# Edge pass of the third network: products by destination last in TensorE's turn, attention terms copied between the message products

## Chip, cores and metric

The kernel runs on one core of a Trainium2 chip. The metric is the device time of one execution in microseconds (us). The core's engines run beside one another and meet at semaphores: TensorE (PE, matrix products), VectorE (DVE), ScalarE (ACT), GpSimd (POOL, here the issuer of gathers) and SyncE (SP, here the issuer of loads and stores).

## What is computed

Four graph networks run one after the other on 3125 nodes and 103125 edges, sorted by destination, each followed by a residual and a layer norm. The change lies in the edge pass of the third network. In that pass two things are computed for each edge. The first is the third network's message and its sum by destination:

```python
h = _silu(edge_scalars @ W_fc1 / sqrt(10));  w = h @ W_fc2 / sqrt(100)
w00, w11, w01, w10 = ...                       # 32 columns each
m00 = w00 * x0e * sh0                          # x0e, x1e: rows of the source nodes
m11 = w11 * einsum('euc,ec->eu', x1e, sh1) / SQ3
m01 = w01[:, :, None] * x0e[:, :, None] * sh1[:, None, :]
m10 = w10[:, :, None] * x1e * sh0[:, :, None]
sums = segment_sum(concatenate([m00, m11, m01, m10]), edge_dst)
```

The second belongs to the fourth network and depends on the edge's time alone, so it is done beside the first: the time encoding and its attention terms, 8 numbers for each edge.

```python
tw = relu(layer_norm(edge_time[:, None] @ ta_w1 + ta_b1))
tw = clip(tanh(tw @ ta_w2 + ta_b2), -3, 3)
a_edge = ((tw @ W_edge).reshape(-1, HEADS, C) * att_edge).sum(-1)     # for both attention layers
```

## The kernel before

Nodes are cut into 25 buckets of 128, edges into 806 tiles of 128. An item is a tile with a bucket; a tile on a bucket boundary stands in two items. There are 832 items (padding included), handled in 52 turns of 16; a turn has four steps, each for a quad of 4 items. So the pass has 208 steps. Each engine runs its own program over the same steps. `group_step` (line 336) goes through an engine's list `parts` of pairs (function, lag): in step s a part with lag n handles quad s - n. The order in the list is the order of the instructions in the engine's queue, and nothing reorders them.

TensorE in step s: `hidden` (L960) of quad s, the first layer of the edge weights; `tw_first` (L1004) of quad s, the first layer of the time encoding, into the PSUM bank `tw1_ps`; `edge_w` (L969) of s - 1; `tw_second` (L1011) of s - 1; `by_dest` (L986) of s - 3, the messages times the one-hot columns, which sums them by destination; `tw_third` (L1022) of s - 2, the attention terms, written into the first 32 columns of the same bank `tw1_ps`.

VectorE in step s: `tw_copy` (L1758) of s - 3, which takes the attention terms out of `tw1_ps` into `ae_ring`; `tw_relu` (L1750) of s, which reads `tw1_ps`; `messages_and_sums` (L1735 ff.), which is `messages` of s - 2 (L1691 to L1711: the products dot, t01, m00, the reduction, m10, m01, m11) and the addition of the sums of s - 4 (L1718); `heads` (L1576), the one-hot columns of s. Where the four items of a quad have one bucket, TensorE accumulates them in one place and DVE adds once. At a bucket boundary it adds each item by itself (`add_tile`, L1725), at the four places `between(0)` to `between(3)` in the messages.

So `tw1_ps` goes round: product of quad s, relu of s, attention terms of s - 2, their copy, product of s + 1. The semaphores `tw1`, `tw_relu`, `tw3`, `tw_copied` order this.

ScalarE has the silu (L1252), the copy and scaling of the edge weights (L1264, L1268) and the tanh (L1274). GpSimd gathers the source rows of each item, one indirect DMA each (L586), into a ring of 16 items, and waits for the messages of the quad that had the slot. SyncE loads for each step the edge features (L479; one DMA, or four where a bucket boundary lies in the quad) and then the times (L502), and once in a turn it stores `ae_ring` when the four copies are in it (L509); the copy of the next turn's first quad waits for that store (`ae_out`).

Of the kernel before, what the change touches and what calls it, by code (L numbers as in the profile page):

```python
# [31 lines left out]
ALU = mybir.AluOpType  # L32
# [40 lines left out]
GROUP = 4  # L73
# [29 lines left out]
def gnn_kernel(nc, io, out):  # L103
    with ExitStack() as ctx:
# [5 lines left out]
        def S(name):  # L110

            if name not in sems:
                sems[name] = ctx.enter_context(nc.semaphore(name))
            return sems[name]
# [88 lines left out]
        def cut(a, k):  # L203
            return a.rearrange("p (a b) -> p a b", b=k)
# [43 lines left out]
        ae_ring = G[2][:, IPAD + 4 * TW_COLS:IPAD + 4 * TW_COLS + RING * 8]  # L248
        taln_kept = G[5][:, CSPLIT:CSPLIT + D]
        tw1_ps, tw2_ps = ps[:, 2 * 512:3 * 512], ps[:, 3 * 512:4 * 512]  # L250
# [85 lines left out]
        def group_step(i, g, parts, first=False):  # L336

            for part, lag in parts:
                if g >= lag:
                    part(i, i * QUADS + (g - lag), g - lag)  # L340
                elif not first:
                    part(i - 1, i * QUADS + (g - lag), g - lag + QUADS)
# [358 lines left out]
        def _(pe):  # L701
# [93 lines left out]
            def count_edges():  # L795


                for k in range(CBLOCKS):
                    pe.matmul(packed_sum[:, k * P:(k + 1) * P], zeros[:], zeros[:], start=True, stop=False,
                              skip_group_check=True)  # L800
                with pe.Fori(0, TURNS) as i:
                    for u in range(RING):
                        c = u % CRING
                        if c == 0:
                            _, buckets = nc.values_load_multi_w_load_instructions(
                                bk_row[0:1, bass.ds(i * RING + u, CRING)], engines=(mybir.EngineType.PE,), min_val=0,
                                max_val=BUCKETS - 1)

                        pe.wait_ge(S("count_zeroed"), buckets[c] + 1)
                        pe.wait_ge(S("count_ready"), i * RING + (u + 1))  # L810
                        for k in range(CBLOCKS):
                            last = pe.matmul(packed_sum[:, k * P:(k + 1) * P],  # L812
                                             src_hot[:, c * CW + k * P:c * CW + (k + 1) * P],
                                             dst_hot[:, c * P:(c + 1) * P], start=False, stop=False,
                                             skip_group_check=True)
                        last.then_inc(S("count_done"), 1)
# [180 lines left out]
            def tw_first(i, k, g, begin=False):  # L997

                pe.wait_ge(S(f"tw_in{g % 2}"), i * (16 * QUADS // 2) + 16 * (g // 2 + 1))

                pe.wait_ge(S("tw_copied"), k + 1)
                if begin and k:
                    pe.wait_ge(S("tw_relu"), k)
                pe.matmul(tw1_ps, tw1_w[:], tw_ring[:, g % 2 * TW_COLS:(g % 2 + 1) * TW_COLS], start=True,  # L1004
                          stop=True).then_inc(S("tw1"), 1)
# [8 lines left out]
            def tw_third(i, k, g, later=3):  # L1014
                pe.wait_ge(S("tw_tanh"), k + 2)
                if later < 3:
                    pe.wait_ge(S("tw_copied"), k + 3)

                pe.wait_ge(S("tw_relu"), k + later)
                for j in range(GROUP):  # L1020
                    a = g % 2 * TW_COLS + j * P
                    last = pe.matmul(tw1_ps[:, j * 8:(j + 1) * 8], tw_th[:, a:a + P], attw[:], start=True, stop=True,  # L1022
                                     skip_group_check=True)
                last.then_inc(S("tw3"), 1)
# [5 lines left out]
            pe.sem_inc(S("tw1"), 2)  # L1030
            pe.sem_inc(S("tw2"), 2)
            pe.sem_inc(S("tw3"), 2)
            parts = [(hidden, 0), (lambda i, k, g: tw_first(i, k, g, True), 0), (edge_w, 1), (tw_second, 1), (by_dest, 3),
                     (tw_third, 2)]
            for g in range(QUADS):
                group_step(0, g, parts, first=True)
            parts[1] = (tw_first, 0)
            with pe.Fori(1, TURNS) as i:
                for g in range(QUADS):
                    group_step(i, g, parts)  # L1040
            parts[-1] = (lambda i, k, g: tw_third(i, k, g, 2 if g == 2 else 1), 2)
            for g in range(3):
                group_step(TURNS, g, [x for x in parts if x[1] > g])

# [328 lines left out]
        def _(dve):  # L1373
            vec = nc.vector
            count = [0]

            def link(ins):

                count[0] += 1
                ins.then_inc(S("dve_link"), 1)  # L1380
                dve.wait_ge(S("dve_link"), count[0])
# [287 lines left out]
            item_columns(shT, 1)  # L1669
            link(vec.memset(sums, 0.0))  # L1670

            def messages(i, k, g, between=lambda j: None):
                row = cut(rows[:, g * GROUP * P:(g + 1) * GROUP * P], P)
                y0, y1 = row[:, :, 0:MUL], row[:, :, MUL:P].rearrange("p j (c u) -> p j c u", u=MUL)
                wt = cut(w_ring[:, (g % 2) * 512:(g % 2 + 1) * 512], P)
                w00, w10, w11, w01 = (wt[:, :, a * MUL:(a + 1) * MUL] for a in range(4))
                msg = cut(msg_ring[:, (g % 2) * GROUP * 256:(g % 2 + 1) * GROUP * 256], 256)
                m00, m11 = msg[:, :, 0:MUL], msg[:, :, MUL:2 * MUL]
                m01, m10 = (msg[:, :, a:a + 3 * MUL].rearrange("p j (c u) -> p j c u", u=MUL) for a in (64, 160))
                t01 = cut(mul_tmp[:, 0:GROUP * MUL], MUL)  # L1680
                dot = mul_tmp[:, GROUP * MUL:GROUP * 4 * MUL]
                d = cut(dot_sum, MUL)
                sh = cut(shT[:, bass.ds(k * (4 * GROUP), 4 * GROUP)], 4)
                sh1 = sh[:, :, 1:4].unsqueeze(3).to_broadcast([P, GROUP, 3, MUL])

                def vectors(a):

                    return a.unsqueeze(2).to_broadcast([P, GROUP, 3, MUL])

                dve.wait_ge(S(f"row_in{g}"), i * (16 * GROUP) + 16 * GROUP)  # L1690
                vec.tensor_tensor(dot.rearrange("p (j c u) -> p j c u", c=3, u=MUL), y1, sh1,  # L1691
                                  ALU.mult).then_inc(S("prod"), 1)
                between(0)

                dve.wait_ge(S("w_copied"), k + 3)
                dve.wait_ge(S("msg"), k + 2)
                vec.tensor_tensor(t01, w01, y0, ALU.mult).then_inc(S("prod"), 1)
                between(1)

                dve.wait_ge(S("sums_ps"), k + 1)  # L1700
                vec.tensor_tensor(m00, y0, w00, ALU.mult)
                dve.wait_ge(S("prod"), k * 3 + 1)
                vec.tensor_reduce(d, dot.rearrange("p (j c u) -> p j u c", c=3, u=MUL), AX,  # L1703
                                  ALU.add).then_inc(S("prod"), 1)
                between(2)
                vec.tensor_tensor(m10, y1, vectors(w10), ALU.mult)
                between(3)
                dve.wait_ge(S("prod"), k * 3 + 2)
                vec.tensor_tensor(m01, vectors(t01), sh1, ALU.mult)
                dve.wait_ge(S("prod"), k * 3 + 3)  # L1710
                vec.tensor_tensor(m11, d, w11, ALU.mult).then_inc(S("msg"), 1)  # L1711
# [23 lines left out]
            def messages_and_sums(i, k, g):  # L1735
                one_bucket = dve.value_load(quad_row[0:1, bass.ds(k - 2, 1)], min_val=0, max_val=BUCKETS)  # L1736
                with dve.If(one_bucket > 0):
                    messages(i, k, g)
                    add_together(k - 2, g, one_bucket)
                with dve.Else():  # L1740
                    messages(i, k, g, between=lambda j: add_tile(k - 2, g, j))
# [8 lines left out]
                vec.tensor_scalar(tw_act[:, g % 2 * TW_COLS:(g % 2 + 1) * TW_COLS], tw1_ps, 0.0, None,  # L1750
                                  ALU.max).then_inc(S("tw_relu"), 1)

            def tw_copy(i, k, g):
                dve.wait_ge(S("tw3"), k + 3)
                if g == 0:

                    dve.wait_ge(S("ae_out"), i * 16 + 16)
                vec.tensor_copy(ae_ring[:, g * GROUP * 8:(g + 1) * GROUP * 8],  # L1758
                                tw1_ps[:, 0:GROUP * 8]).then_inc(S("tw_copied"), 1)

            dve.sem_inc(S("msg"), 2)
            dve.sem_inc(S("summed"), 2 * GROUP)
            dve.sem_inc(S("tw_copied"), 3)
            parts = [(tw_copy, 3), (tw_relu, 0), (messages, 2), (add_up, 4), (heads, 0)]
            full = [(tw_copy, 3), (tw_relu, 0), (messages_and_sums, 2), (heads, 0)]
            for g in range(QUADS):
                group_step(0, g, parts if g < 4 else full, first=True)
            with dve.Fori(1, TURNS) as i:
# [290 lines left out]
```

## Time and profile before

| | |
|---|---|
| median of 3 runs | 5575.39 us (5567.2 to 5576.82) |
| the profiled execution's own time | 5563.0 us |
| its span | 5561.2 us |
| PE busy | 3591.6 us (65%) |
| DVE busy | 3060.8 us (55%) |
| POOL busy | 2846.2 us (51%) |
| ACT busy | 965.7 us (17%) |

The page's slices of 139 us each show the stages; the pass in question lies in slices 11 to 20:

```
PE   0566679999799999999775520266665550166655
DVE  4777730111377777777638970544445991544444
POOL 2000024100277777777306777777761777777771
PEclk9777789999899999999876655566666665556666
```

A digit is the busy share of a slice in tenths; PEclk is the clock that TensorE was granted, in tenths of full speed. How a timeline row reads: start, duration, engine, line, operation, what it writes and reads, shapes, how many instructions are merged, and in brackets how long the engine stood before it and what released it.

### The profile page before, as it was taken

The numbers are of one execution on the slowest core, as the hardware profiler recorded it, in microseconds if no ns is written. First come the engines' busy times: TensorE is split into PE (matmuls) and PEld (weight loads), VectorE is DVE, ScalarE is ACT, GpSimd is POOL, SyncE is SP. The second block draws the span as 40 slices with busy tenths as digits, with TensorE's granted clock in tenths as the row PEclk, the third lists the DMA queues.
The fourth block names the chain that finished last, engine by engine and source line by source line (L and its number), as shares of the span: only waits on it lengthen the run. The fifth ranks groups of instructions, "written<-read, shape, count | busy, mean of one in ns | idle before, by whom it ended". The sixth has DMA issues, their size and how long they took to land.

```text
span 5561.2 us, 96014 instructions
## 1 busy us (share of the span) xinstructions
PE 3591.6 (65%) x22609; PEld 2752.2 (49%) x22610; DVE 3060.8 (55%) x7001; ACT 965.7 (17%) x1878; POOL 2846.2 (51%) x2908
## 2 busy tenths in 40 slices
PE   0566679999799999999775520266665550166655
PEld 0455544555466666776555520255554550155554
DVE  4777730111377777777638970544445991544444
ACT  0233320010144444444212200000001210000001
POOL 2000024100277777777306777777761777777771
PEclk9777789999899999999876655566666665556666
DMA  2200011100122222222104562556661553566661
GB/s 55 26 0 0 0 30 52 30 1 1 67 70 68 67 69 69 69 71 67 30 27 98 107 176 59 149 164 193 192 182 41 108 110 91 154 165 193 193 184 55
DMA packets 562066, 484.60 MB, mean 87 GB/s; under 512 B 192481, under 2 KB 468841, under 8 KB 559260
## 3 DMA queue, kind: packets, MB, share of 16 engines
q0 software_dynamic: 86864, 172.48, 12.9%
q1 hardware_dynamic: 395884, 172.96, 11.8%
q10 hardware_dynamic: 79200, 137.73, 8.0%
q8 instruction: 55, 0.90, 0.1%
q14 instruction: 63, 0.52, 0.0%
HBM read 337.28 MB, written 145.62 MB: 87 GB/s over the span
## 4 chain that ended last, share of the span: by engine, by line
PE 33%; POOL 21%; issue 18%; DVE 14%; DVEq 5%; DMA 3%; ACT 2%; SPq 1%; ACTq 0%; POOLq 0%; PEldq 0%
POOL mem L586 19%; PE ps L822 9%; PE ps L780 6%; PE ps L812 5%; PE ps L706 2%; DVE rings L1576 2%; DVE mem L1703 2%; DVEq L1736 2%; PE ps L1004 1%; DVE rings L1504 1%; POOL gat L586 1%; DVE rings L1591 1%; PE ps L735 1%; PE ps L729 1%; PE ps L986 1%
## 5 line engine op out<-in xcount | busy, mean ns | idle before, releaser
L586 POOL DMA_INDIRECT mem<-tab,srcI x1616 | 1645.0, 1018 | 854.2 <-issue 486.5
L780 PE MATMUL ps<-rings 128*128 128x128 f32 x3328 | 772.0, 404 | 449.3 <-DVE rings L1591 381.2
L586 POOL DMA_INDIRECT rings<-tab,srcI x832 | 860.4, 1034 | 383.7 <-issue 239.5
L780 PEld LDWEIGHTS ps<-rings 128*128 128x128 f32 x3328 | 661.6, 295 | 559.7 <-issue 559.7
L1576 DVE TENSOR_TENSOR rings<-iota,dloc 128x512 f32<-128x512 f32 x624 | 429.4, 689 | 646.4 <-PE ps L780 627.3
L812 PE MATMUL ps<-rings,mem 128*128 128x128 bf16 x4160 | 366.9, 261 | 230.7 <-DVE rings L1504 182.4
L822 PE MATMUL ps<-mem 128*128 128x512 fp8e4 (+1 forms) x2450 | 485.3, 361 | 24.4 <-ACT mem L1199 15.5
L812 PEld LDWEIGHTS ps<-rings,mem 128*128 128x128 bf16 x4160 | 319.5, 120 | 278.2 <-DVE rings L1504 278.0
L608 POOL CAST mem<-mem 128x208 bf16<-128x208 f32 (+2 forms) x54 | 23.9, 443 | 760.5 <-issue 611.6
L986 PE MATMUL ps<-mem,rings 128*128 128x256 f32 x1664 | 408.0, 390 | 0.7 <-DVE mem L1718 0.7
L986 PEld LDWEIGHTS ps<-mem,rings 128*128 128x128 f32 x1664 | 330.0, 198 | 147.5 <-issue 111.6
L1502 DVE TENSOR_SCALAR mem<-mem 128x640 bf16<-128x640 f16 x832 | 319.7, 384 | 129.4 <-PE ps L812 127.4
L822 PEld LDWEIGHTS ps<-mem 128*128 128x128 bf16 x2450 | 227.3, 99 | 277.9 <-issue 21.7
L1144 ACT ACTIVATE mem<-mem 128x512 f32<-128x512 f32 (+1 forms) x63 | 35.1, 580 | 1761.3 <-DVE mem L1608 1761.3
L1591 DVE TENSOR_TENSOR rings<-rings,mem 128x512 f32<-128x512 f32 x416 | 287.2, 691 | 48.7 <-DMA rings<-rows_d 48.5
L1076 PE MATMUL ps<-mem 128*128 128x100 bf16 x3276 | 265.3, 272 | 72.4 <-DVE mem L1836 72.4
L748 PE MATMUL ps<-weights,small 128*4 128x128 f32 (+1 forms) x7 | 2.6, 374 | 471.2 <-DVE small L1798 471.2
L1076 PEld LDWEIGHTS ps<-mem 128*128 128x128 bf16 x3276 | 251.1, 136 | 89.0 <-issue 68.9
L1504 DVE TENSOR_SCALAR rings<-mem,dloc 128x128 bf16<-128x128 f16 x832 | 257.5, 309 | 0.0
L969 PE MATMUL ps<-weights,mem 100*128 100x128 f32 x1664 | 256.1, 300 | 0.0
L1264 ACT ACTIVATE mem<-ps,mem 128x64 f32<-128x64 f32 x832 | 192.8, 314 | 350.5 <-PE ps L969 336.8
L969 PEld LDWEIGHTS ps<-weights,mem 100*128 100x128 f32 x1664 | 214.4, 202 | 51.1 <-issue 50.9
(304 smaller groups left out, 5200.6 us busy)
## 6 DMA issues: line engine op xcount, KB each, us to landing
rows_d<-mem SPq DMA_DIRECT2D x404, 256.0 KB
rings<-rows_d ACTq DMA_DIRECT2D x376, 256.0 KB
mem<-tab,srcI POOLq DMA_INDIRECT x1616
mem<-ea_d SPq DMA_DIRECT2D x188, 90.0 KB
rings<-tab,srcI POOLq DMA_INDIRECT x832
rings<-rows_d ACTq DMA_DIRECT2D x160, 64.0 KB
run<-mem ACTq DMA_DIRECT2D x4, 1612.0 KB, 6.6
mem<-seg_d ACTq DMA_DIRECT2D x2, 3224.0 KB, 11.4
```

The lines of the kernel that those rows point to most:

```text
L586: pool.indirect_dma_start(dst, None, table, bass.IndirectOffsetOnAxis(index, 0)).then_inc(S(sem), 16)
L780: return pe.matmul(ps[:, bass.ds(place, P)], hot[:, u * P:(u + 1) * P], rows[:, u * P:(u + 1) * P], start=False, stop=False, skip_group_ch ...
L812: last = pe.matmul(packed_sum[:, k * P:(k + 1) * P], src_hot[:, c * CW + k * P:c * CW + (k + 1) * P], dst_hot[:, c * P:(c + 1) * P], start ...
L822: pe.matmul(ps[:, a:b], parts16[part][:, k * P:(k + 1) * P], counts[:, k, a:b], start=(part == 0 and k == 0), stop=False, skip_group_check ...
L969: last = pe.matmul(ps[:, 512 + j * P:512 + (j + 1) * P], hid_ring[:, ((g % 2) * GROUP + j) * P:((g % 2) * GROUP + j + 1) * P], w["wfc2"][0 ...
L986: last = pe.matmul(ps[:, o:o + 256], hot[:, u * P:(u + 1) * P], msg_ring[:, m:m + 256], start=(j == 0 or not together), stop=(j == GROUP - ...
L1076: last = pe.matmul(z_candidates(j, j + 1), zhotT[:, (s * ZR + j) * P:(s * ZR + j + 1) * P], ztab[:, part * 100:(part + 1) * 100], start=(p ...
L1264: nc.scalar.activation(dst[:, 0:2 * MUL], src[:, 0:2 * MUL], ACT.Copy, scale=shT[:, bass.ds(k * (4 * GROUP) + 4 * j, 1)])
L1502: vec.tensor_scalar(src_hot[:, c * CW:(c + 1) * CW], node_iota16, src_col[:, bass.ds(i * RING + u, 1)], None, ALU.is_equal)
L1504: vec.tensor_scalar(dst_hot[:, c * P:(c + 1) * P], node_iota16[:, 0:P], dloc[:, bass.ds(i * RING + u, 1)], src_weight[:, bass.ds(i * RING ...
L1576: return vec.tensor_tensor(cut(hot[:, g * GROUP * P:(g + 1) * GROUP * P], P), iota[:].unsqueeze(1).to_broadcast([P, GROUP, P]), wide(dloc[ ...
L1591: vec.tensor_tensor(cut(group, C), cut(group, C), wide(pT[:, bass.ds(k * (4 * GROUP), 4 * GROUP)], C), ALU.mult).then_inc(S("item_ready"), 1)
```

## The change

On TensorE `by_dest` and `tw_third` change places in `parts`, so the products by destination (of quad s - 3) come last in the step and the attention terms (of s - 2) come right behind `tw_second`. The last turn's entry is renumbered with it. On VectorE `tw_copy` is taken out of the lists, where it stood at the head of a step with lag 3, and is called within `messages`, behind the product m10, which itself moves ahead of `between(2)`. It has the lag of the messages then, 2: the terms of quad s - 2 are copied in step s instead of step s + 1. Its two waits (`tw3`, and for the first quad of a turn `ae_out`) go with it. At a boundary quad, the third and the fourth addition (`between(2)`, `between(3)`) now stand side by side behind it. No instruction is added or dropped.

```diff
--- before.py
+++ after.py
@@ -1030,15 +1030,15 @@
             pe.sem_inc(S("tw1"), 2)
             pe.sem_inc(S("tw2"), 2)
             pe.sem_inc(S("tw3"), 2)
-            parts = [(hidden, 0), (lambda i, k, g: tw_first(i, k, g, True), 0), (edge_w, 1), (tw_second, 1), (by_dest, 3),
-                     (tw_third, 2)]
+            parts = [(hidden, 0), (lambda i, k, g: tw_first(i, k, g, True), 0), (edge_w, 1), (tw_second, 1),
+                     (tw_third, 2), (by_dest, 3)]
             for g in range(QUADS):
                 group_step(0, g, parts, first=True)
             parts[1] = (tw_first, 0)
             with pe.Fori(1, TURNS) as i:
                 for g in range(QUADS):
                     group_step(i, g, parts)
-            parts[-1] = (lambda i, k, g: tw_third(i, k, g, 2 if g == 2 else 1), 2)
+            parts[-2] = (lambda i, k, g: tw_third(i, k, g, 2 if g == 2 else 1), 2)
             for g in range(3):
                 group_step(TURNS, g, [x for x in parts if x[1] > g])
 
@@ -1669,6 +1669,14 @@
             item_columns(shT, 1)
             link(vec.memset(sums, 0.0))
 
+            def tw_copy(i, k, g):
+                dve.wait_ge(S("tw3"), k + 3)
+                if g == 0:
+
+                    dve.wait_ge(S("ae_out"), i * 16 + 16)
+                vec.tensor_copy(ae_ring[:, g * GROUP * 8:(g + 1) * GROUP * 8],
+                                tw1_ps[:, 0:GROUP * 8]).then_inc(S("tw_copied"), 1)
+
             def messages(i, k, g, between=lambda j: None):
                 row = cut(rows[:, g * GROUP * P:(g + 1) * GROUP * P], P)
                 y0, y1 = row[:, :, 0:MUL], row[:, :, MUL:P].rearrange("p j (c u) -> p j c u", u=MUL)
@@ -1702,8 +1710,9 @@
                 dve.wait_ge(S("prod"), k * 3 + 1)
                 vec.tensor_reduce(d, dot.rearrange("p (j c u) -> p j u c", c=3, u=MUL), AX,
                                   ALU.add).then_inc(S("prod"), 1)
+                vec.tensor_tensor(m10, y1, vectors(w10), ALU.mult)
+                tw_copy(i, k, g)
                 between(2)
-                vec.tensor_tensor(m10, y1, vectors(w10), ALU.mult)
                 between(3)
                 dve.wait_ge(S("prod"), k * 3 + 2)
                 vec.tensor_tensor(m01, vectors(t01), sh1, ALU.mult)
@@ -1750,19 +1759,11 @@
                 vec.tensor_scalar(tw_act[:, g % 2 * TW_COLS:(g % 2 + 1) * TW_COLS], tw1_ps, 0.0, None,
                                   ALU.max).then_inc(S("tw_relu"), 1)
 
-            def tw_copy(i, k, g):
-                dve.wait_ge(S("tw3"), k + 3)
-                if g == 0:
-
-                    dve.wait_ge(S("ae_out"), i * 16 + 16)
-                vec.tensor_copy(ae_ring[:, g * GROUP * 8:(g + 1) * GROUP * 8],
-                                tw1_ps[:, 0:GROUP * 8]).then_inc(S("tw_copied"), 1)
-
             dve.sem_inc(S("msg"), 2)
             dve.sem_inc(S("summed"), 2 * GROUP)
             dve.sem_inc(S("tw_copied"), 3)
-            parts = [(tw_copy, 3), (tw_relu, 0), (messages, 2), (add_up, 4), (heads, 0)]
-            full = [(tw_copy, 3), (tw_relu, 0), (messages_and_sums, 2), (heads, 0)]
+            parts = [(tw_relu, 0), (messages, 2), (add_up, 4), (heads, 0)]
+            full = [(tw_relu, 0), (messages_and_sums, 2), (heads, 0)]
             for g in range(QUADS):
                 group_step(0, g, parts if g < 4 else full, first=True)
             with dve.Fori(1, TURNS) as i:
```

## Rows read from the trace of the kernel before

**Rows 1.** Stretches: length, then PE, PEld, DVE, ACT, POOL busy, PEclk, DMA share, GB/s

```profile
1530.00:2700.00 1170.00, 1073.69 (x5636) 814.96 (x5635) 904.62 (x2276) 480.27 (x1412) 833.80 (x806) 0.95 0.24 69
...
2073.00:2077.00 4.00, 3.69 (x11) 2.46 (x12) 3.10 (x9) 1.19 (x5) 3.08 (x4) 0.60 0.18 49
```

**Rows 2.** Waits from 1491 to 2718 us: us in total, times, longest

```profile
DVE mem L1750 <- PE ps L1004: 136.6, 208, 3.4
...
PE ps L1004 <- DVE mem L1758: 85.0, 143, 2.9
```

**Rows 3.** Timeline of an ordinary step, TensorE's rows

```profile
2033.76 0.37 PE L1004 MATMUL ps<-mem,tw_w 27*128 27x512 bf16 x1 [0.22 <-DVE mem L1758]
...
2034.06 1.16 PE L969 MATMUL ps<-weights,mem 100*128 100x128 f32 x8
...
2035.05 1.02 PE L1011 MATMUL ps<-mem,weights 128*128 128x512 f32 x2
...
2035.91 1.89 PE L986 MATMUL ps<-mem,rings 128*128 128x256 f32 x8
...
2037.64 0.95 PE L1022 MATMUL ps<-attw,mem 128*128 128x8 f32 x8
...
2038.45 0.40 PE L960 MATMUL ps<-mem,hid_w 90*100 90x512 bf16 x1
...
2038.90 0.38 PE L1004 MATMUL ps<-mem,tw_w 27*128 27x512 bf16 x1
```

**Rows 4.** The same step, rows of DVE

```profile
2034.16 0.69 DVE L1750 TENSOR_SCALAR mem<-ps 128x512 f32<-128x512 f32 x1 [0.56 <-PE ps L1004]
...
2037.05 0.56 DVE L1709 TENSOR_TENSOR mem<-mem 128x384 f32<-128x384 f32 x1
...
2038.65 0.19 DVE L1758 COPY mem<-ps 128x32 f32<-128x32 f32 x1
...
2039.41 0.69 DVE L1750 TENSOR_SCALAR mem<-ps 128x512 f32<-128x512 f32 x1 [0.57 <-PE ps L1004]
```

**Rows 5.** Timeline of a boundary step and the step behind it

```profile
2066.04 0.69 DVE L1750 TENSOR_SCALAR mem<-ps 128x512 f32<-128x512 f32 x1 [0.65 <-PE ps L1004]
...
2070.72 0.55 DVE L1706 TENSOR_TENSOR mem<-rings,mem 128x384 f32<-128x384 f32 x1
...
2073.31 0.37 PE L1004 MATMUL ps<-mem,tw_w 27*128 27x512 bf16 x1 [2.68 <-DVE mem L1758]
...
2073.61 1.90 PE L969 MATMUL ps<-weights,mem 100*128 100x128 f32 x8
2073.72 0.69 DVE L1750 TENSOR_SCALAR mem<-ps 128x512 f32<-128x512 f32 x1 [0.55 <-PE ps L1004]
...
2080.29 0.37 PE L1004 MATMUL ps<-mem,tw_w 27*128 27x512 bf16 x1 [0.22 <-DVE mem L1758]
```

**Rows 6.** Groups of instructions from 1491 to 2718 us: busy, mean ns, idle before

```profile
L586 POOL DMA_INDIRECT rings<-tab,srcI x832 | 860.4, 1034 | 383.7 <-issue 239.5 <-DVE mem L1711 111.0 <-DMA tab<-mem 33.2
...
L1725 DVE TENSOR_TENSOR mem<-mem,ps 128x256 f32 x80 | 33.7, 421 | 20.7 <-issue 18.0
```

**Rows 7.** Timeline, rows of POOL: a gather at the start and one in the steady part

```profile
1492.59 0.94 POOL L586 DMA_INDIRECT rings<-tab,srcI  x1 [0.30 <-issue]
...
2037.09 1.34 POOL L586 DMA_INDIRECT rings<-tab,srcI  x1 [0.30 <-issue]
```

**Rows 8.** Timeline: SP's four loads for a boundary quad and TensorE behind them

```profile
2120.25 7.59 SPq L479 DMA_DIRECT2D mem<-ea_d  x4
...
2122.71 0.37 PE L1004 MATMUL ps<-mem,tw_w 27*128 27x512 bf16 x1 [0.23 <-issue]
...
2128.11 0.81 SPq L502 DMA_DIRECT2D mem<-tw_d  x1
...
2130.42 0.38 PE L1004 MATMUL ps<-mem,tw_w 27*128 27x512 bf16 x1 [2.62 <-DMA mem<-tw_d]
```

## Prediction

> **What bounds the kernel now.** I read the page's slices first: the edge pass of the third network is the stretch in which DVE, PE, ACT and POOL are all busy together, and only there does the change act. The table of stretches then gives it: from 1530 to 2700 us PE is busy 1073.69 of 1170 us at a granted clock of 0.95, DVE 904.62, POOL 833.80 [rows 1]. No engine is idle enough to be ignored, so shares of busy time decide nothing; the waits do. The list of waits shows a ring of two engines: DVE waits 136.6 us in 208 steps for TensorE's `tw_first` product (L1004), and TensorE waits 85.0 us in 143 steps before that same product for DVE's copy of the attention terms (L1758) [rows 2]. One step handles a group of four tiles ("quad"); there are 208.
>
> The timeline of one ordinary step shows the ring. `tw_first` of step s may overwrite the PSUM bank only when `tw_copy` has emptied it; `tw_relu` then reads it. On DVE copy and relu stand side by side, so between them DVE has nothing to do but sit out TensorE's product: copy at 2038.65, relu at 2039.41, 0.57 us of it idle [rows 4]. TensorE in turn has just finished `hidden` and waits for the copy. From 2080.29 to 2122.71 eight ordinary steps pass in 42.42 us, 5.30 us each [rows 5, 8].
>
> About every 8.67 steps (208 over 24 bucket boundaries) comes a quad with tiles of two buckets; its sums are added tile by tile (80 adds of L1725, so 20 such steps [rows 6], all of the pattern that follows). DVE's step is then 7.68 us (relu 2066.04 to relu 2073.72), TensorE stands 2.68 us before `tw_first`, and right behind it the granted clock is 0.60, a mixture of its two levels 1.2 and 2.4 GHz, so that the next step takes 6.98 us (2073.31 to 2080.29) although TensorE waits for nobody [rows 1, 5]. The pair costs 14.75 us where two ordinary steps cost 10.60: 4.15 us more.
>
> POOL issues 832 gathers, the second at 1492.59 us: 860.4 us busy, 239.5 us of issue time, 111.0 us waiting for a free ring slot, 1210.9 us together [rows 6, 7]. One gather is 1.034 + 0.30 us, four are 5.34 us. So POOL is hardly faster than an ordinary step; it has air only because boundary steps are long. The 1210.9 us are 5.82 per step.
>
> **The change, part by part.** No instruction is added or removed; 208 copies of 0.18 us move on DVE, and on TensorE 8 matmuls of `tw_third` trade places with 8 of `by_dest`.
>
> (1) TensorE's step. Start to start in an ordinary step [rows 3]: `tw_first` 0.30, `edge_w` 0.99, `tw_second` 0.86, `by_dest` 1.73, `tw_third` 0.81, `hidden` 0.45 up to the next `tw_first`. Sum 5.14, and the 0.45 contains a wait for the copy (2038.65 + 0.19 is 0.06 before the product). With the copy long done, `hidden` should take what `tw_first`, a product of the same 512 columns, takes: 0.30. That gives 4.99; the bounds are 4.99 and 5.14, and I take 4.99 because the copy's end is so close to the product's start.
>
> (2) DVE's step. From relu to the end of the fourth product (start of L1709) 2.89 us, the copy 0.18, from L1709 to where the copy stood 1.60 [rows 4]: 4.67 us, against 5.25 now. The 0.57 us go because relu no longer follows the copy whose consequence it needs.
>
> (3) Does the copy find its products there? `tw_third` now starts right behind `tw_second`, 2.15 us after `tw_first`, and takes 0.95: 3.10. The copy is due at 0.40 + 2.89 = 3.29 [rows 3, 4]. It fits by 0.2 us. If it did not, DVE would stand in the middle of its messages, with the rest of the quad's products, the sums and the one-hot columns queued behind it. `tw_third` waits for relu of the same step, done at 0.40 + 0.69 = 1.09, due 2.15: fits. The next `tw_first` is due 4.99 and the copy done at 3.47: fits with 1.5 us. So the ring is cut, and TensorE's wait (0 to 0.3) and half of DVE's (4.99 - 4.67 = 0.32 stays) are gone. `by_dest` ends 0.8 us later than now, but DVE adds its sums one step later; it costs nothing, and its cover, that step's distance, isn't thin.
>
> (4) Boundary steps. DVE's step loses the 0.57 us too; the copy lands after the fourth product, now 4.68 us after relu (2066.04 to 2070.72), less the add moved behind (0.34), plus the product (0.46): 4.8 us [rows 5]. The last two adds then stand together without a product between them to cover their register loads; I bound that at 0 to 0.6 us and take 0.3, so the step is 7.4. TensorE: `tw_first` due 4.6 after relu, copy done at 5.0: 0.4 idle. `tw_third` due 7.25, but relu of the next step, which it needs, ends at 7.4 + 0.7 = 8.1: 0.9 idle. So 2.68 us in one piece become 1.3 in two. Whether the clock still falls is open: it fell behind 2.68 us [rows 5] and not behind 0.23 us [rows 8]; 0.4 and 0.9 lie between. Bounds 0 and 1.7 us (6.98 - 5.30); I take 0.4, nearer the small waits.
>
> (5) SP's queue. A boundary quad needs four feature loads, 7.59 us, and the `tw` load stands behind them: issued 2128.11, product only at 2130.42 after 2.62 us of waiting, here not hidden behind a boundary step of DVE [rows 8]. From the first feature load to the product 10.2 us; two steps of 4.99 give 10.0, so this is on edge at each boundary: 0 to 1.5 us, I take 0.5. The store of terms also stands behind these loads, and the copy of the next turn's first quad waits for it. The copy is now a step earlier, so this cover shrinks by 5.3 us. For the quarter of boundaries that fall in the last slot of a turn, loads, `tw` load, store and about 2.3 us to land (the `tw` load's 2128.11 to 2130.42) make 12 us after `hidden`, where the copy is due at 8.5: up to 3.4 us. Averaged 0 to 1.2 us per boundary; I take 0.7.
>
> Ring of PE and DVE per boundary period: 8.67 x 4.99 = 43.3, + 1.3 + 0.4 + 0.5 + 0.7 = 46.2 us, against 50.4 now (1210.9 / 24).
>
> (6) POOL per period: 8.67 x 5.34 = 46.3 us. It doesn't change and now **is the bound**, level with the ring. Its waits can fall from 111.0 us to the one before the first message, about 7: at most 104 us. Bounds for one gather: the first ones, with DVE idle, take 0.94 [rows 7], so 4.97 per quad; with DVE at work the mean is 1.034, and the long ones start under a DVE product of two SBUF operands (2037.09, 1.34 us, under L1709 at 2037.05) [rows 4, 7]. DVE keeps all these products and does them in less time, so I take 1.034.
>
> By the Trainium skill, page "SBUF — State Buffer" (practical consequences under its single rule), a VectorE instruction with two SBUF inputs contends with a GpSimd instruction that reads SBUF, and whichever starts second is blocked fully. The long gather under L1709 agrees. It speaks against the change: by it a faster DVE keeps POOL at 5.34 and POOL ends at 46.3; without it POOL would be at 43.1 and the ring alone the bound, (50.4 - 46.2) x 24 = 101 us instead of 90.
>
> **Sum.** Two chains level at 46.2 and 46.3 hinder each other now and then, so I don't book all 104 us: 12 to 15 us are kept as remaining waits. Gain 90 us. The profiled run is 5563.0 us, span 5561.2; the median of the three timed is 5575.4, 12.4 above. So 5473 for a profiled run, **5485** for the median.
>
> **The rivals.** (A) Gathers get shorter, as they meet other DVE instructions, and the SP waits don't occur: ring 8.67 x 4.99 + 1.7 = 45.0, gain (50.45 - 45.0) x 24 = 131: 5444. For it: 0.94 is the commonest duration. Against: mean 1.034 over 832. (B) The clock still falls at each boundary and SP's stalls are at their bounds: 43.3 + 1.3 + 1.7 + 1.5 + 0.6 = 48.4, gain 48: 5527. For it: it falls at a boundary now. Against: half the standing time, in two pieces. (C) Slower: TensorE's many small waits (POOL-bound steps leave 0.35 us in each) pull the clock to 1.2 GHz for long. Where it is low now, `edge_w` takes 1.90 instead of 1.16 us [rows 3, 5]; a whole step, 4.99 x 1.90 / 1.16, would take 3.2 us more, and up to 5.0 if all doubles; I take 4.7. It decides from 90 / 4.7 = 19 such steps on; with 30 the time is 5626. Against it: 0.3 us per step is what TensorE waits now, and the clock holds between boundaries. (D) The change doesn't do what it says: the 0.2 us of (3) is missing, DVE stands in mid-step for `tw_third` and TensorE then for relu, so that 5.30 is only changed for another 5.30 and the boundaries lose what SP costs: 5575. Against: rows 3 and 4 leave room on both sides.
>
> **How the numbers follow.** Forecast (POOL and ring level, 5455 to 5515) 0.60; A 0.12, B 0.17, C 0.05, D 0.06. The range takes in A and B: 5440 to 5530. A difference of 0.2% (11 us) is about what a measurement of this kernel can tell from none: faster 0.88, same 0.06, slower 0.06.
>
> **What would show it.** Right: the wait of L1750 for L1004 falls under 70 us, that of L1004 for the copy nearly to zero, PE's ordinary step near 5.0 wherever rows are there; DVE's first product (L1691) begins to wait for the gathers' DMA; POOL's wait for L1711 falls below 30 us while its mean gather stays near 1.03; the stretch of gathers is about 1120 us. Wrong: a DVE wait at the copy in ordinary steps (D), a granted clock under 0.95 in the stage (B, C), gathers under 1.0 us (A), or a first product that never waits (the ring is the bound and POOL isn't).

## The result, and the profile after

| | before | after |
|---|---|---|
| median of 4 runs each | 5571.3 us (5566.79 to 5576.82) | 5475.83 us (5471.56 to 5481.53) |
| ratio | | 0.9835, 95% interval 0.9823 to 0.9847 |
| the profiled execution's own time | 5563.0 us | 5479.1 us |
| its span | 5561.2 us | 5477.3 us |
| stretch of the gathers | 1210.9 us | 1122.5 us |

Faster by 95 us; 5485 was predicted. The stretch of the gathers is that of the group of L586: busy time and idle time without the 33.2 us ahead of the first gather. It is 88.4 us shorter, and the profiled span 83.9, so the gain lies in the pass that was changed. In the new kernel DVE's copy is L1677, its relu L1759, the first message product L1699, the products m10 and m01 L1713 and L1718, the last message product L1720, the adds L1727 and (tile by tile) L1734. Groups of instructions after, columns as in [rows 6]:

```profile
L586 POOL DMA_INDIRECT rings<-tab,srcI x832 | 853.5, 1026 | 302.2 <-issue 247.4 <-DMA tab<-mem 33.2 <-DVE mem L1720 21.6
...
L1699 DVE TENSOR_TENSOR mem<-rings,mem 128x384 f32<-128x384 f32 x208 | 116.1, 558 | 71.5 <-issue 62.4 <-DMA rings<-tab,srcI 9.0
```

The waits from 1491 to 2640 us, as in [rows 2]:

```profile
DVE mem L1759 <- PE ps L1004: 86.8, 176, 3.3
...
POOL rings L586 <- DVE mem L1720: 21.6, 19, 7.4
PE ps L1004 <- DMA mem<-tw_d: 17.3, 8, 5.3
...
DVE mem L1677 <- DMA ae_d<-mem: 12.1, 10, 1.9
PE ps L1022 <- DVE mem L1759: 10.6, 20, 0.6
...
PE ps L1004 <- DVE mem L1677: 9.0, 22, 0.7
...
DVE mem L1677 <- PE ps L1022: 2.3, 3, 1.2
```

TensorE's wait for the copy fell from 85.0 to 9.0 us, POOL's wait for a free slot from 111.0 to 21.6, and DVE's wait for the product from 136.6 to 86.8 only. The stretches, as in [rows 1]: the pass, a boundary step, four ordinary steps, and a step behind a late load:

```profile
1530.00:2600.00 1070.00, 1040.55 (x5625) 769.86 (x5626) 889.74 (x2270) 477.02 (x1407) 818.43 (x798) 1.00 0.26 74
2027.00:2033.00 6.00, 5.40 (x28) 3.81 (x28) 5.84 (x16) 2.14 (x7) 4.78 (x5) 1.00 0.29 86
2038.00:2058.00 20.00, 20.00 (x112) 15.09 (x111) 16.88 (x45) 9.50 (x28) 15.73 (x15) 1.00 0.27 76
2081.00:2089.00 8.00, 8.00 (x28) 5.79 (x27) 4.41 (x11) 1.78 (x6) 6.17 (x7) 0.59 0.29 82
```

In ordinary steps PE is busy 20.00 of 20.00 us: TensorE itself is the bound there. The granted clock of the pass rose from 0.95 to 1.00. The same in the timeline, TensorE in an ordinary step (against [rows 3]):

```profile
2038.19 0.39 PE L1004 MATMUL ps<-mem,tw_w 27*128 27x512 bf16 x1
2038.51 1.16 PE L969 MATMUL ps<-weights,mem 100*128 100x128 f32 x8
2039.50 1.02 PE L1011 MATMUL ps<-mem,weights 128*128 128x512 f32 x2
2040.36 0.95 PE L1022 MATMUL ps<-attw,mem 128*128 128x8 f32 x8
2041.17 1.97 PE L986 MATMUL ps<-mem,rings 128*128 128x256 f32 x8
2042.98 0.38 PE L960 MATMUL ps<-mem,hid_w 90*100 90x512 bf16 x1
2043.30 0.39 PE L1004 MATMUL ps<-mem,tw_w 27*128 27x512 bf16 x1
```

No row has a wait, and the step is 5.11 us from start to start. DVE beside it (against [rows 4]):

```profile
2038.71 0.69 DVE L1759 TENSOR_SCALAR mem<-ps 128x512 f32<-128x512 f32 x1 [0.52 <-PE ps L1004]
...
2041.63 0.18 DVE L1677 COPY mem<-ps 128x32 f32<-128x32 f32 x1
...
2043.81 0.69 DVE L1759 TENSOR_SCALAR mem<-ps 128x512 f32<-128x512 f32 x1 [0.40 <-PE ps L1004]
```

The copy finds its terms; the relu still waits 0.40, because DVE is faster than TensorE and not because of the ring. A boundary step and the step behind it, TensorE (against [rows 5]):

```profile
2021.55 0.38 PE L1004 MATMUL ps<-mem,tw_w 27*128 27x512 bf16 x1
...
2027.15 0.37 PE L1004 MATMUL ps<-mem,tw_w 27*128 27x512 bf16 x1 [0.42 <-DVE mem L1677]
...
2029.92 1.03 PE L1022 MATMUL ps<-attw,mem 128*128 128x8 f32 x8 [0.46 <-DVE mem L1759]
...
2033.09 0.38 PE L1004 MATMUL ps<-mem,tw_w 27*128 27x512 bf16 x1
```

The 2.68 us in one piece are now 0.42 and 0.46, and the pair of steps takes 11.54 us instead of 14.75. On the mean of the 20 pairs it is 11.65 us, and 15.20 before: the 20 pairs ran from 14.45 to 16.46, and the 14.75 of [rows 5] is on the short side. Ordinary steps give (5.30 - 5.10) x 168 = 34 us, the pairs (15.20 - 11.65) x 20 = 71, together 105 of which 88.4 arrive. An estimate of what the 71 are: TensorE's standing at the 20 boundaries was 53.8 us and is 19.6 (9.0 + 10.6), 34 us less, and the other 37 are the clock, which no longer falls behind it. Most of what does not arrive is SP's queue: TensorE's waits for the times and DVE's for the store are 17.3 + 12.1 us, where before they were 15.2 and none. In the stretch shown here, a boundary quad's four loads and what stands behind them (against [rows 8]; SP, then TensorE):

```profile
2070.34 7.59 SPq L479 DMA_DIRECT2D mem<-ea_d  x4
2078.21 0.81 SPq L502 DMA_DIRECT2D mem<-tw_d  x1
...
2080.77 0.38 PE L1004 MATMUL ps<-mem,tw_w 27*128 27x512 bf16 x1 [1.67 <-DMA mem<-tw_d]
```

Behind such a wait the clock falls in this profile too (0.59 from 2081 to 2089), in few places, while before it fell behind the standing at each of the 20 boundaries (the next step took 6.8 us or more).

### The profile page after: what moved, and what is told of

The parts are those of the page before. It is cut to its first block, busy times and chain, and to the rows that moved or that the text cites. A ratio compares the mean times of both kernels' runs of the same rounds, so it can differ in the third digit from the quotient of the medians.

```text
span 5477.3 us, 95963 instructions
## 1 busy us (share of the span) xinstructions
PE 3565.8 (65%) x22609; PEld 2711.7 (50%) x22610; DVE 3048.9 (56%) x7001; ACT 963.6 (18%) x1878; POOL 2839.7 (52%) x2908
## 4 chain that ended last, share of the span: by engine, by line
POOL 34%; PE 34%; issue 17%; DVE 7%; DMA 2%; ACT 2%; DVEq 1%; SPq 1%; ACTq 0%; POOLq 0%; PEldq 0%
POOL mem L586 20%; POOL rings L586 11%; PE ps L822 9%; PE ps L780 7%; PE ps L812 6%; PE ps L706 2%; PE ps L986 1%; DVE rings L1504 1%; POOL gat L586 1%; DVE rings L1591 1%; PE ps L735 1%; PE ps L729 1%; PE ps L741 1%; POOL seg_d L683 1%; PE ps L969 1%
## 5 line engine op out<-in xcount | busy, mean ns | idle before, releaser
L586 POOL DMA_INDIRECT mem<-tab,srcI x1616 | 1648.3, 1020 | 851.0 <-issue 487.7
L586 POOL DMA_INDIRECT rings<-tab,srcI x832 | 853.5, 1026 | 302.2 <-issue 247.4
L986 PEld LDWEIGHTS ps<-mem,rings 128*128 128x128 f32 x1664 | 301.8, 191 | 38.1 <-issue 3.7
L1022 PEld LDWEIGHTS ps<-attw,mem 128*128 128x128 f32 x1664 | 216.8, 192 | 118.6 <-issue 118.5
L969 PE MATMUL ps<-weights,mem 100*128 100x128 f32 x1664 | 242.7, 289 | 0.0
L1064 PE MATMUL ps<-mem 128*128 128x128 bf16 x1092 | 106.9, 271 | 198.5 <-DVE mem L1823 198.5
```

Of the source, the lines that this page charges most:

```text
L586: pool.indirect_dma_start(dst, None, table, bass.IndirectOffsetOnAxis(index, 0)).then_inc(S(sem), 16)
L969: last = pe.matmul(ps[:, 512 + j * P:512 + (j + 1) * P], hid_ring[:, ((g % 2) * GROUP + j) * P:((g % 2) * GROUP + j + 1) * P], w["wfc2"][0 ...
L986: last = pe.matmul(ps[:, o:o + 256], hot[:, u * P:(u + 1) * P], msg_ring[:, m:m + 256], start=(j == 0 or not together), stop=(j == GROUP - ...
```

## The experiments

All medians are of four timed runs (six for the order alone); each ratio is to the kernel before, measured beside it, with its 95% interval. The theory: the ring is cut and POOL now ends last, level with the ring of TensorE and DVE. The rivals: TensorE alone ends last; or the gain is the clock's.

**The changed kernel again**, as the base of the others.

> The changed kernel as it is, on the same chip as its halves: a ratio to the kernel before of 0.983 to 0.985. It is the yardstick of the three others.

5476.16 us, 0.9833 (0.9816 to 0.9849), stretch of the gathers 1123.2 us. The gain repeats.

**The order of TensorE alone**, from the kernel before; the copy stays at the head of DVE's step:

```diff
-            parts = [..., (tw_second, 1), (by_dest, 3), (tw_third, 2)]
+            parts = [..., (tw_second, 1), (tw_third, 2), (by_dest, 3)]
```

> Only TensorE's order is changed; the copy stays at the head of DVE's step, in front of relu. Theory (the gain comes from where the copy stands on DVE): relu still waits 0.55 us for tw_first in each step, an ordinary step stays 5.30 us, TensorE still stands 2.7 us at a boundary: ratio 0.998 to 1.002. Rival (the gain is TensorE's own, from sums and terms in the other order): 0.984 as for the whole change.

5591.31 us, 1.0039 (1.0027 to 1.0052), stretch 1238.3 us: slower. DVE still sits out the product behind the copy, and the clock of the pass is lower than before, 0.93:

```profile
1921.06 0.18 DVE L1758 COPY mem<-ps 128x32 f32<-128x32 f32 x1
1921.80 0.69 DVE L1750 TENSOR_SCALAR mem<-ps 128x512 f32<-128x512 f32 x1 [0.55 <-PE ps L1004]
```

```profile
1530.00:2600.00 1070.00, 997.43 (x5040) 732.38 (x5039) 805.94 (x2037) 429.77 (x1260) 743.28 (x723) 0.93 0.25 67
```

So TensorE's order does not help by itself; it makes room for the copy.

**The copy alone**, from the kernel before, with `by_dest` still ahead of `tw_third`:

```diff
-                between(2)
                 vec.tensor_tensor(m10, y1, vectors(w10), ALU.mult)
+                tw_copy(i, k, g)
+                between(2)
...
-            parts = [(tw_copy, 3), (tw_relu, 0), (messages, 2), (add_up, 4), (heads, 0)]
+            parts = [(tw_relu, 0), (messages, 2), (add_up, 4), (heads, 0)]
```

> Only the copy is moved; TensorE keeps by_dest before tw_third. The terms are then ready 4.83 us after tw_first (0.30 + 0.99 + 0.86 + 1.73 + 0.95) instead of 3.10. Rival D of the prediction: DVE stands about 1.5 us at the copy in each step, and the step stays near 5.3 or longer: 0.998 or above. Other theory: DVE's standing only shifts it behind TensorE; the copy takes 0.24 us, hidden 0.31, so tw_first is hardly late: ordinary step 5.10 to 5.20 us, a boundary costs 1.8 us more, the clock holds: 0.984 to 0.989, and a DVE wait of some 250 us at the copy that costs nothing.

5513.69 us, 0.9900 (0.9883 to 0.9916), stretch 1147.8 us: about 60% of the gain. Here DVE does stand in the middle of its messages, for 180 us in all (groups, then the copy in an ordinary step):

```profile
L586 POOL DMA_INDIRECT rings<-tab,srcI x832 | 824.3, 991 | 356.7 <-issue 232.2 <-DVE mem L1720 91.2 <-DMA tab<-mem 33.3
...
L1677 DVE COPY mem<-ps 128x32 f32<-128x32 f32 x208 | 39.7, 191 | 182.5 <-PE ps L1022 180.3 <-DMA ae_d<-mem 1.9
```

```profile
2058.80 0.68 DVE L1759 TENSOR_SCALAR mem<-ps 128x512 f32<-128x512 f32 x1
...
2062.22 0.19 DVE L1677 COPY mem<-ps 128x32 f32<-128x32 f32 x1 [0.74 <-PE ps L1022]
```

Yet the ordinary step is 5.22 us on the mean, between 5.30 and 5.10: the wait at the copy (0.74) has taken the place of the wait at the relu, which is gone (17.0 us in the whole pass, 136.6 before). Rival D's mechanism exists, but at 0.12 us a step, not 0.20. The new order on TensorE buys those 0.12 us, about 20 of the 37 us between this kernel and the changed one. The rest must lie at the boundaries and the late loads (TensorE waits 24.8 us for the times here, 17.3 in the changed kernel); it was not taken apart.

**The copy at the end of the messages**, behind m11, in the changed kernel. Ordinary steps don't feel it; at a boundary the adds and two products come ahead of it:

```diff
                 vec.tensor_tensor(m10, y1, vectors(w10), ALU.mult)
-                tw_copy(i, k, g)
                 between(2)
...
                 vec.tensor_tensor(m11, d, w11, ALU.mult).then_inc(S("msg"), 1)
+                tw_copy(i, k, g)
```

> The changed kernel with the copy at the very end of the messages instead of behind m10. In an ordinary step the copy then ends 4.65 us after tw_first, before the 5.10 at which the next one is due: nothing changes there. At a boundary TensorE stands about 2.0 us in one piece where it was 0.45 and 0.6. If the clock holds: 20 x 1.0 = 20 us more than the changed kernel, ratio 0.987. If it falls behind 2.0 us in one piece: 20 x 1.5 more, ratio 0.992 or above, and half clock in some twenty places again.

5519.62 us, 0.9923 (0.9896 to 0.9949), stretch 1162.1 us. Its ordinary step is 5.10 as well; at the boundaries TensorE stands 2 us in one piece, and the clock falls behind it (timeline, then stretches):

```profile
2047.43 0.38 PE L1004 MATMUL ps<-mem,tw_w 27*128 27x512 bf16 x1
...
2054.63 0.37 PE L1004 MATMUL ps<-mem,tw_w 27*128 27x512 bf16 x1 [2.03 <-DVE mem L1677]
...
2058.88 3.76 PE L986 MATMUL ps<-mem,rings 128*128 128x256 f32 x8
...
2063.00 0.40 PE L1004 MATMUL ps<-mem,tw_w 27*128 27x512 bf16 x1
```

```profile
1530.00:2600.00 1070.00, 1021.56 (x5380) 758.79 (x5379) 858.38 (x2173) 457.07 (x1344) 776.98 (x770) 0.96 0.27 72
...
2056.00:2061.00 5.00, 5.00 (x16) 3.77 (x16) 3.86 (x10) 1.86 (x6) 3.88 (x4) 0.52 0.29 75
```

`by_dest` takes 3.76 us instead of 1.97. So of the change's gain some 44 us (5519.6 - 5475.8) hang on where the copy stands among the adds.

**The copy still earlier at boundary quads**, right behind the second add:

```diff
                 between(1)
+                if early:
+                    tw_copy(i, k, g)
...
-                    messages(i, k, g, between=lambda j: add_tile(k - 2, g, j))
+                    messages(i, k, g, between=lambda j: add_tile(k - 2, g, j), early=True)
```

> The changed kernel with the copy, at boundary quads only, right behind the second addition instead of behind m10: some 1.5 us earlier, so that tw_first does not stand 0.45 us there. 20 x 0.45 = 9 us less than the changed kernel if nothing else limits; 0 to 5 us if relu of the next step, for which tw_third waits, ends the boundary anyway. Ratio 0.982 to 0.9835.

5489.12 us, 0.9859 (0.9842 to 0.9875), stretch 1129.5 us: no better than the change, rather some 13 us worse (the intervals still touch). `tw_first` no longer stands at a boundary, but now `tw_third` waits for the relu in one piece:

```profile
1803.03 0.38 PE L1004 MATMUL ps<-mem,tw_w 27*128 27x512 bf16 x1
...
1806.39 1.03 PE L1022 MATMUL ps<-attw,mem 128*128 128x8 f32 x8 [1.03 <-DVE mem L1762]
1807.42 3.60 PE L986 MATMUL ps<-mem,rings 128*128 128x256 f32 x8
...
1811.24 0.38 PE L1004 MATMUL ps<-mem,tw_w 27*128 27x512 bf16 x1
```

```profile
1530.00:2600.00 1070.00, 1042.98 (x5560) 770.93 (x5559) 880.41 (x2246) 472.92 (x1391) 806.44 (x792) 0.98 0.26 74
```

This wait is 0.79 to 1.14 us at the 20 boundaries, and the clock fell behind it at 6 of them. In the changed kernel the standing comes in two pieces; where it is longest it is 1.08 us in all, and the clock held there and at the other 19 boundaries (the changed kernel):

```profile
1979.40 0.37 PE L1004 MATMUL ps<-mem,tw_w 27*128 27x512 bf16 x1 [0.49 <-DVE mem L1677]
...
1982.31 1.03 PE L1022 MATMUL ps<-attw,mem 128*128 128x8 f32 x8 [0.59 <-DVE mem L1759]
1983.31 1.99 PE L986 MATMUL ps<-mem,rings 128*128 128x256 f32 x8
```

**A quarter of the gathers left out** after the first turn; all else is as in the changed kernel (the semaphore counts that wait for the gathers are lowered to match and not shown):

```diff
...
+                if u % GROUP == GROUP - 1 and u >= RING:
+                    continue
                 gather(rows[:, u % RING * P:(u % RING + 1) * P], tabs[0], srcI[:, u:u + 1], f"row_in{k % QUADS}")
```

> The changed kernel without every fourth gather of the third network's edge pass after the first turn, so a quarter of the source rows is stale; POOL needs some 4.0 us per step instead of 5.3. As predicted (POOL is the bound, 5.34 per step): the stage loses 15 us or more against the changed kernel, ratio 0.981 or below. Theory from the trace of the changed kernel (TensorE's 5.10 us are the bound, DVE's 15 short waits for rows cost little): 0 to 6 us, ratio 0.982 to 0.984.

5474.13 us, 0.9827 (0.9811 to 0.9844): as the change. POOL has 204 gathers less to issue and waits instead:

```profile
POOL rings L586 <- DVE mem L1722: 289.7, 185, 7.3
...
DVE mem L1761 <- PE ps L1006: 86.2, 177, 3.3
```

POOL was not what ended last; the relu's wait for TensorE is what it was.

**A quarter of `tw_third` left out** (the fourth tile's terms), which shortens TensorE's step:

```diff
-                for j in range(GROUP):
+                for j in range(GROUP - 1):
```

> The changed kernel without the attention terms of each quad's fourth tile: 6 products of tw_third instead of 8, 0.61 instead of 0.81 us, so TensorE's ordinary step is 4.90. If TensorE alone is the bound: 208 x 0.2 = 42 us less than the changed kernel, ratio 0.976. If POOL stands right behind it (4 x (1.026 + 0.297) = 5.29 us against 5.31 for the mean step): 4 to 12 us less, ratio 0.981 to 0.983, and DVE's first product waits for gathers in most steps.

5467.49 us, 0.9818 (0.9802 to 0.9834). The ordinary step is 4.88 us now, which would be 0.22 x 208 = 46 us; 8 of them arrive, hardly more than the spread of the measurement. The gathers hold back much of the rest (the waits):

```profile
DVE mem L1699 <- DMA rings<-tab,srcI: 63.6, 79, 2.3
DVE mem L1759 <- PE ps L1004: 48.8, 95, 4.1
```

DVE's first product waits for rows in 79 steps instead of 15. The granted clock of the pass is 0.98 here and 1.00 in the changed kernel, so a part of the rest is the clock.

**Both together.**

> Both of the last two cuts. If TensorE and POOL are level: the whole 42 us of TensorE's cut appear now, ratio 0.975 to 0.977, far more than the sum of the two alone. If TensorE alone is the bound, the same as without its terms alone; if DVE (4.67 to 4.7 us a step) or SP is next, 30 us at least.

5446.05 us, 0.9772 (0.9753 to 0.9790): 30 us below the change, where the two alone give 2 and 8. TensorE is the bound and POOL stands right behind it. What keeps back the other 16 of the 46 us is open; the clock is 0.99 here.

**One add instead of four at boundary quads**, in the kernel before and in the changed one (the sums of three tiles of such quads are left out):

```diff
             def add_tile(k, g, j):
+                if j:
+                    return
...
-                vec.tensor_tensor(dst, dst, ps[:, o:o + 256], ALU.add).then_inc(S("summed"), 1)
+                vec.tensor_tensor(dst, dst, ps[:, o:o + 256], ALU.add).then_inc(S("summed"), GROUP)
```

> The kernel before with one addition instead of four at the 20 boundary quads (three tiles' sums are left out), so its boundary steps are as short as others. Both theories expect TensorE's 2.7 us and the fall of the clock to vanish. The ordinary step stays 5.30. With POOL level at 5.34: 1211 - 208 x 5.34 - 7 = some 93 us less, ratio 0.983; nearly the whole gain of the change without the change.

> The changed kernel with the same cut. TensorE needs 5.10 us a step now with nothing to interrupt it. If TensorE alone were the bound: 208 x 0.2 = 42 us less than the kernel before with the same cut, ratio about 0.976. If POOL holds both (5.29 to 5.34 a step): only 2 to 12 us less than that, ratio 0.981 to 0.983, and DVE waits for gathers in most steps.

In the kernel before: 5515.61 us, 0.9903 (0.9885 to 0.9921), 56 us gained and not the 93 expected; TensorE still waits 23.9 us there for the times, 15.2 with all adds. In the changed one: 5481.26 us, 0.9836 (0.9819 to 0.9852), nothing gained over the change. Between the two kernels that leaves 34 us for the change where hardly a boundary step is long: it is near the 42 us expected if TensorE alone is the bound and far from the 2 to 12 of a level POOL, and it is what the ordinary steps come to ((5.30 - 5.10) x 168 = 34). Without the adds DVE has no long step left in either, but the loads come out (waits of the changed kernel with one add):

```profile
PE ps L1004 <- DMA mem<-tw_d: 29.0, 17, 5.3
...
DVE mem L1677 <- DMA ae_d<-mem: 21.5, 10, 3.4
```

That is 50.5 us where the change has 29.4. The reading that fits is that the long boundary step covered SP's four loads, and a shorter one lays them open.

**The times' load and the store ahead of the feature loads** in SP's step, to see whether that queue can be taken off the path:

```diff
                 for g in range(QUADS):
-                    if g + LEAD < QUADS:
-                        feature_step(i, g + LEAD)
...
                     sp.wait_ge(S("tw1"), i * QUADS + (g + 1))
                     sp.dma_start(tw_ring[...], tw16_d[...]).then_inc(S(f"tw_in{g % 2}"), 16)
+                    if g == QUADS - 1:
+                        store()
+                    if g + LEAD < QUADS:
+                        feature_step(i, g + LEAD)
```

> The changed kernel with SP's order turned in each step: the times' load (and once a turn the store of the terms) goes out ahead of the feature loads, so it no longer stands behind four of them at a boundary quad. The waits for these two DMAs, 16.5 us of TensorE's and 12.1 of DVE's in the changed kernel, should all but vanish. If POOL is level with TensorE as thought, at most its remaining 10 us of waiting (17.8 less the 7 at the start) can be gained: 4 to 10 us less than the changed kernel, ratio 0.981 to 0.983. If TensorE alone is the bound: 15 to 25 us less, ratio 0.979 to 0.980.

5483.13 us, 0.9850 (0.9833 to 0.9867): no gain. The copy's wait for the store did go (12.1 to 1.5 us), but the times' wait stayed (14.0 of 17.3), one step later: the next step's load stands behind the same four (SP, then TensorE):

```profile
1666.15 7.60 SPq L479 DMA_DIRECT2D mem<-ea_d  x4
1674.43 0.83 SPq L498 DMA_DIRECT2D mem<-tw_d  x1
```

```profile
1676.86 0.38 PE L1005 MATMUL ps<-mem,tw_w 27*128 27x512 bf16 x1 [2.30 <-DMA mem<-tw_d]
```

Its waits come at steps that were ordinary before, up to 2.6 us in one piece, and the clock of the pass is 0.99, not 1.00. **With both cuts** as well:

> The same order of loads with the fewer gathers and fewer terms together (a quarter of the source rows stale, the fourth tile's terms left out). Without that order the pair gave 30 of the 42 us that TensorE's cut is worth. If SP's loads held back the rest: 10 to 20 us less than the pair alone, ratio 0.973 to 0.976. If DVE or the clock did: no difference, 0.977.

5455.24 us, 0.9796 (0.9780 to 0.9813), no better than the same cuts without it (0.9772). That SP's order held the rest back falls; four loads take 7.6 us, longer than a step of 5.1, wherever they stand in it.

## Why the prediction was right, and where it was not

The size came out (90 us predicted, 88.4 in the gathers' stretch, 95 in the median), but with the wrong engine named as the one that ends last, and in part by luck. The ring of TensorE and DVE was summed to 24 x 46.2 = 1109 us. Its mis-sized terms are 0.11 x 208 = 23 us too little for TensorE's steps and some 12 too much at the boundaries, which makes 1120. The 12 to 15 us that the forecast kept because two level chains would hinder each other happened to cover that gap.

- **(1) TensorE's step: mis-sized.** 4.99 was predicted, 5.10 measured. `edge_w`, `tw_second` and `tw_third` came as summed (0.99, 0.86, 0.81), `tw_first` and `hidden` at 0.32 each where 0.30 was taken. From `by_dest` to `hidden` it is 1.81 us, not 1.73: its cost had been read where `tw_third` followed. 0.11 x 8.67 = 1.0 us per boundary period.
- **(2) DVE's step:** 4.67 predicted; 5.10 - 0.40 of waiting = 4.70 measured.
- **(3) The copy finds its terms:** right. It waits for `tw_third` 2.3 us in 208 steps. The kernel with the copy alone shows what happens without the 0.2 us of room: DVE stands 0.74 us, and the step costs 0.12 more.
- **(4) Boundary steps:** right in kind, two pieces instead of one, and **mis-sized**. The first piece came as predicted (0.4), the second at half (0.9 predicted, 10.6 us in 20 places measured), and of the 0.4 us per boundary for the fall of the clock there came about nothing, 1.00 against 0.95 before. The sum also counts these terms 24 times, though it had found 20 such steps: 24 x 1.7 = 41 us, where the pairs cost 20 x (11.65 - 2 x 5.10) = 29. The late copy shows the other branch (2.03 us, clock 0.52 behind it, 0.9923), the early one the ground between (1.03 us).
- **(5) SP's queue:** right in kind, and in size at most as taken. 0.5 + 0.7 us were taken per boundary; 17.3 + 12.1 = 29.4 us over 24 periods are 1.2. But 7.8 of the 17.3 are the two first waits of the pass, at no boundary, and DVE's 12.1 reach TensorE only in part.
- **(6) "Now is the bound" of POOL: this step failed.** Its price was right (mean 1.026, 46.3 predicted per period; (853.5 + 247.4) / 24 = 45.9 measured). But TensorE needs 208 x 5.10 = 1061 us, + 29 at boundaries, + up to 29.4 for SP, at most 1119 of the 1122.5 us; POOL needs 853.5 + 247.4 = 1100.9 of them, and the 21.6 left over are its waiting. A quarter of the gathers less gives nothing, and with one add at the boundaries the change is still worth 34 us, which is what TensorE's ordinary steps give. That POOL stands close behind was right: a quarter of `tw_third` less gives only 8 us. The mutual hindrance was not seen; in its place stands TensorE's step, 0.11 us longer than summed.

Of the signs, TensorE's wait for the copy (9.0), POOL's wait (21.6, under 30), the mean gather (1.026) and the stretch (1122.5 for about 1120) came. Two did not, and both speak against (6): the relu's wait stayed at 86.8 us, over 70, and the first product waits for rows 9.0 us in 15 places only, hardly at all. They would have told TensorE from POOL in the one profile, without an experiment.

In the trace after, the 129 gathers from 1500 to 2600 us that start under the product L1718, which has two SBUF inputs, take 1.16 us on the mean and up to 1.43; the 133 that start under the reduction L1711, which has one, take 0.94, as the first gathers of the pass do. By the Trainium skill, page "SBUF — State Buffer" (practical consequences under its single rule), a VectorE instruction with two SBUF inputs contends with a GpSimd instruction that reads SBUF, and whichever starts second is blocked. The trace agrees in who slows whom; a full block of each is not shown, as some of the 129 take 0.94 us too. DVE kept its products, and the mean gather its price: 1.026 us, 1.034 before. Why it is 0.991 in the kernel with the copy alone is open.

Rivals A (shorter gathers) and C (a slow clock for long) did not occur. B (the clock still falls) is what one misplaced copy makes of the kernel. D is real as a mechanism and small as a price.

## What to carry to other kernels

Where two engines pass one buffer back and forth, put other work on each between the release and the next use; a consumer right behind its own release sits out the producer in every step. Price both sides of such a ring with instructions in their new neighbourhood: `by_dest` took 1.73 us from start to start ahead of `tw_third` and 1.81 ahead of `hidden`, and 0.1 us a step can decide which engine ends last. And read from the wait rows, not from sums level to 0.2%, which engine that is: in the ordinary steps here TensorE's rows show no wait, and DVE's do.

## What the runs showed that was not expected

In these profiles the clock went with how the idle time was cut, and not only with its sum. In the changed kernel two pieces of 0.42 and 0.46 us, and at the longest of 0.49 and 0.59, left it at 1.00 at all 20 boundaries. One piece of 0.79 to 1.14 us brought the lower level at 6 of 20 (0.58 in the four us behind the one shown, 0.98 over the pass), one of 1.8 to 2.3 us at 14 of 20 (0.52 and 0.96), one of 2.5 to 2.9 us, in the kernel before, at all 20. `by_dest`, 1.97 us at the full clock, takes 3.60 to 3.76 in the two steps shown: the step with 1.03 us of standing is 8.21 us long (1803.03 to 1811.24), the change's with 0.46 us 5.94 (2027.15 to 2033.09).

Half a change was worse than none: TensorE's new order alone made the kernel 0.4% slower, at a lower clock (0.93), although its ordinary step, 5.14 to 5.38 us, is about that of before. The time is lost in the step behind the standing: 8.2 to 9.8 us there, 6.8 to 8.4 before. With `by_dest` last, its products too ran at the lower clock (3.76 us at 1685.81 in that profile, 2.02 at 2077.01 before). Why the clock stays low for longer there is open.

Work taken away (three of four adds) gave nothing in the changed kernel, most likely because the long step had covered the four loads in SP's queue. To shorten that queue itself, say with one load for a boundary quad, was not tried.
